# Normalising on ScalarE, statistics spread over an image's steps, and half of the swap issued by ScalarE

## What was changed

VectorE's normalise moves to ScalarE, between the copy of the shared result and the rounding, as an activation with scale and bias (`shift0` = -mean x scale). The direction of the swap from the high partitions to the low ones is issued by ScalarE's queue right behind its high part; SyncE keeps the other one. The aggregation is split: `join_tuples` at step 23 aggregates the first 26 chunks and writes the outcome as one tuple, and `stats_parts` at step 29 aggregates this tuple and the last ones. `scale_of_group` now stands ahead of `take_part`, the sums of the edge rows and `border_of_group` get steps of their own.

```diff
-    AGGR_STEP, SCALE_STEP = NC - 3, NC - 2
+    JOIN_STEP, AGGR_STEP, SCALE_STEP = NC - 9, NC - 3, NC - 2
+    JOINED = JOIN_STEP + BEFORE - NC + 1
...
-                for (i0, i1), (o0, o1) in ((LO, HI), (HI, LO)):
-                    for slot, j, rows in swaps(ch):
-                        k = buf(ch, j)
-                        sp.dma_start(xh[o0:o1, slot:slot + rows, :],
-                                     xn[i0:i1, k:k + rows, :]).then_inc(xh_in[n % 2], 16)
+                for slot, j, rows in swaps(ch):
+                    k = buf(ch, j)
+                    sp.dma_start(xh[HI[0]:HI[1], slot:slot + rows, :],
+                                 xn[LO[0]:LO[1], k:k + rows, :]).then_inc(xh_in[n % 2], 16)
...
                 ins.then_inc(xn_rdy, 1)
+                act.wait_ge(xn_rdy, n + 1)
+                for slot, j, rows in swaps(ch):
+                    k = buf(ch, j)
+                    nc.scalar.dma_start(xh[LO[0]:LO[1], slot:slot + rows, :],
+                                        xn[HI[0]:HI[1], k:k + rows, :]).then_inc(xh_in[n % 2], 16)
...
+            def normalise(n):
+                img, i = divmod(n, NC)
+                if i == 0:
+                    act.wait_ge(norm_rdy, img + 1)
+
+                act.wait_ge(xl_rdy, n)
+                for at, j, rows in taken(img, Chunk(n)):
+                    ins = nc.scalar.activation(xc[:, j:j + rows], ring[:, at:at + rows * W], ACT.Identity,
+                                               bias=shift0[:, 0:1], scale=rstd0[:, 0:1])
+                ins.then_inc(xc_rdy, 1)
...
                 keep_shared(t)
+                if t + 2 < ALL:
+                    normalise(t + 2)
                 if t >= LAG:
                     round_b(t - LAG)
...
+            def join_tuples(img):
+                steps = Steps(stats_chain, STATS_STEPS, img)
+                dve.wait_ge(bn_done, (img - 1) * NC + JOINED)
+                steps.link(nc.vector.bn_aggr(aggr, first_tuples))
+                nc.vector.memset(joined[:, 0:1], float(JOINED * CE))
+                nc.vector.tensor_copy(joined[:, 1:2], aggr[:, 0:1])
+                steps.link(nc.vector.tensor_scalar(joined[:, 2:3], aggr[:, 1:2], float(JOINED * CE), None, ALU.mult))
...
-                steps.link(nc.vector.bn_aggr(aggr, bnt[:].rearrange("p n s -> p (n s)")))
+                steps.link(nc.vector.bn_aggr(aggr, last_tuples if img > 0 else flat))
...
+                if scaling:
+                    scale_of_group(img + 1)
                 for g in parts_at(t):
                     if g < ALL:
                         take_part(g)
                 if t > LAG:
                     add_right(*of(t - LAG - 1))
                 if img + 1 < NB:
-                    if a == AGGR_STEP:
+                    if a == 10:
+                        edge_row(img + 1, 0)
+                    elif a == JOIN_STEP:
+                        join_tuples(img + 1)
+                    elif a == AGGR_STEP:
                         stats_parts(img + 1)
-                    elif a == SCALE_STEP:
-                        scale_of_group(img + 1)
-                if t + 2 < ALL:
-                    dve.wait_ge(xl_rdy, t + 2)
-                    normalise(*of(t + 2))
-                if a == SCALE_STEP and img + 1 < NB:
-                    border_of_group(img + 1)
+                    elif a == NC - 1:
+                        edge_row(img + 1, NC - 1).then_inc(edge_rdy, 1)
+                        dve.wait_ge(edge_rdy, img + 1)
+                        border_of_group(img + 1)
```

More of the change, by code:

```diff
@@ L234, in conv_preact @@
         border_rdy = sem("border_ready")
+        edge_rdy = sem("edge_row_ready")
         prep_done = sem("preparation_done")
@@ L834, in take_borders, with edge_row @@
                 if img > 0:
-                    ins = nc.vector.reduce_sum(colp[:, :, i], edge_columns(at, G), AX.X)
+                    return nc.vector.reduce_sum(colp[:, :, i], edge_columns(at, G), AX.X)
+                return edge_row(img, i) or ins
+            def edge_row(img, i):
+                at, ins = place(img, i), None
                 for edge, (p0, p1), lo in ((0, LO, at), (NC - 1, HI, at + CE - W)):
@@ L922, in link @@
                     dve.wait_ge(self.sem, self.count)
-            STATS_STEPS = 10
+            STATS_STEPS = 12
             def take_part(g):
@@ L931, in take_part @@
                 take_borders(img, i).then_inc(bn_done, 1)
+            flat = bnt[:].rearrange("p n s -> p (n s)")
+            cut = 12 * JOINED
+            first_tuples, joined, last_tuples = flat[:, 0:cut], flat[:, cut - 3:cut], flat[:, cut - 3:12 * NC]
+            def join_tuples(img):
[5 more added lines that the diff above has]
+                steps.link(nc.vector.tensor_scalar(joined[:, 2:3], aggr[:, 1:2], float(JOINED * CE), None, ALU.mult))
             def stats_parts(img):
-                steps = Steps(stats_chain, STATS_STEPS, img)
+                steps = Steps(stats_chain, STATS_STEPS, img, 2)
                 if img > 0:
@@ L946, in stats_of_group @@
                 dve.wait_ge(gath_rdy, img + 1)
-                steps = Steps(stats_chain, STATS_STEPS, img, 1)
+                steps = Steps(stats_chain, STATS_STEPS, img, 3)
                 nc.vector.reduce_sum(st[:, 3:4], psL[:, 0, 4:8], AX.X)
@@ L959, in scale_of_group @@
             def scale_of_group(img):
-                steps = Steps(stats_chain, STATS_STEPS, img, 4)
+                steps = Steps(stats_chain, STATS_STEPS, img, 6)
                 dve.wait_ge(xc_rdy, img * NC)
@@ L975, in border_of_group @@
             def border_of_group(img):
-                steps = Steps(stats_chain, STATS_STEPS, img, 9)
+                steps = Steps(stats_chain, STATS_STEPS, img, 11)
                 steps.link(nc.vector.scalar_tensor_tensor(out=parts6[:, 0, :], in0=counts, scalar=mean0[:, 0:1],
@@ L1046, in _ @@
             link(ins)
+            spare_steps = Steps(stats_chain, STATS_STEPS, 0)
+            spare_steps.link(nc.vector.memset(spare[:], 0.0))
+            spare_steps.link(nc.vector.memset(spare[:], 0.0))
             stats_parts(0)
@@ L1070, in _ @@
                     add_layer0(*of(t - 1))
-                if a == SCALE_STEP and img + 1 < NB:
+                scaling = a == SCALE_STEP and img + 1 < NB
+                if scaling:
                     stats_of_group(img + 1)
@@ L1082, in _ @@
                 if img + 1 < NB:
-                    if a == AGGR_STEP:
-                        stats_parts(img + 1)
-                    elif a == SCALE_STEP:
-                        scale_of_group(img + 1)
-                if t + 2 < ALL:
-                    dve.wait_ge(xl_rdy, t + 2)
-                    normalise(*of(t + 2))
-                if a == SCALE_STEP and img + 1 < NB:
-                    border_of_group(img + 1)
+                    if a == 10:
[3 more added lines that the diff above has]
+                    elif a == AGGR_STEP:
+                        stats_parts(img + 1)
+                    elif a == NC - 1:
+                        edge_row(img + 1, NC - 1).then_inc(edge_rdy, 1)
+                        dve.wait_ge(edge_rdy, img + 1)
+                        border_of_group(img + 1)
             add_layer0(*of(ALL - 1))
```

## The computation

```python
# layer 0: group norm (32 groups of 2 channels), depthwise 3x3, three 64x64 channel mixes
x = x + _L0_conv_ref(_gn(x), depthwise, pointwise, attention, global_attention)
# layer 1: group norm, sign, 3x3 convolution with weights sign(w) * mean|w|
x = x + _L1_conv_ref(_gn(x), L1_conv_w)

def _gn(v, G=32, eps=1e-5):
    g = v.reshape(B_, G, C_ // G, H_, W_)
    m = jnp.mean(g, axis=(2, 3, 4), keepdims=True)
    s = jnp.var(g, axis=(2, 3, 4), keepdims=True)
    return ((g - m) / jnp.sqrt(s + eps)).reshape(v.shape)
```

## The kernel as it stood

| what | value |
|---|---|
| median of 3 runs | 1868.76 us (1866.41 to 1871.59) |
| profiled execution, its time | 1866.56 us |
| profiled execution, its span | 1864.8 us |
| PE busy | 1753.7 us (94%) |
| DVE busy | 1683.8 us (90%) |
| ACT busy | 1078.4 us (58%), 1410 instructions |
| POOL busy | 937.7 us (50%) |
| normalise on DVE (L994) | 262 instructions, 235.9 us |
| high part on ACT (L449) | 262 instructions, 270.7 us |
| signs on ACT (L467) | 270 instructions, 297.6 us |
| swapped rows (xh<-xn), issued by SP | 690 transfers |

### One profiled run, no edit

How to read it: one execution, slowest core, us unless ns; L and a number is a source line. 1 busy time by engine, 2 the same in 40 slices (tenths; PEclk the granted TensorE clock), 3 DMA queues, 4 the chain that set the end, 5 groups by cost and what they waited for, 6 DMA issues and landing times.

```text
span 1864.8 us, 75082 instructions
## 1 busy us (share of the span) xinstructions
PE 1753.7 (94%) x32458; PEld 1341.4 (72%) x32458; DVE 1683.8 (90%) x2525; ACT 1078.4 (58%) x1410; POOL 937.7 (50%) x702
## 2 busy tenths in 40 slices
PE   0499999999999999999999999999999999999997
PEld 0299996856565555765658999689986999766554
DVE  6789999999989999999999999999999999978886
ACT  2166665666556665666656666566655666566664
POOL 1255554555455554555545555455545555555552
PEclk9999999999999999999999999999999999999999
DMA  9758786777777776777767777677777777645554
GB/s 304 187 132 203 201 200 177 201 195 206 181 188 197 200 200 180 199 200 202 201 174 193 206 201 201 175 202 202 202 186 183 202 202 200 156 118 124 123 120 115
DMA packets 333993, 346.86 MB, mean 186 GB/s; under 512 B 27152, under 2 KB 301904, under 8 KB 333664
## 3 DMA queue, kind: packets, MB, share of 16 engines
q1 hardware_dynamic: 324768, 332.94, 69.7%
q10 hardware_dynamic: 8448, 8.39, 1.5%
q0 software_dynamic: 448, 0.73, 0.2%
HBM read 134.95 MB, written 134.22 MB: 144 GB/s over the span
## 4 chain that ended last, share of the span: by engine, by line
PE 82%; DVE 7%; DMA 5%; SPq 4%; issue 1%; ACT 1%; POOL 0%; DVEq 0%; ACTq 0%
PE psA L577 63%; PE psB L577 13%; PE psL L642 3%; DMA xh<-xn 3%; PE psA L662 3%; DMA ring<-in_x 2%; SPq L304 2%; SPq L287 2%; DVE bnt L822 1%; DVE ring L1039 1%; ACT xn L449 1%; DVE psL L1030 1%; DVE smalls L938 1%; DVE xc L994 1%; DVE ring L1014 1%
## 5 line engine op out<-in xcount | busy, mean ns | idle before, releaser
L577 PE MATMUL psA<-xh,W0h 64*64 64x512 f16 (+1 forms) x9216 | 982.5, 377 | 29.1 <-DMA xh<-xn 22.7
L577 PE MATMUL psA<-xl,W0h 64*64 64x512 f16 x9216 | 969.4, 378 | 0.0
L361 POOL TENSOR_TENSOR xl<-xc,xn 128x1024 f16<-128x1024 f32 (+2 forms) x347 | 586.5, 1703 | 663.7 <-ACT xn L449 652.5
L577 PEld LDWEIGHTS psA<-xl,W0h 64*64 64x64 f16 x9216 | 540.5, 107 | 121.6 <-issue 3.8
L577 PE MATMUL psA<-xh,W0l 64*64 64x512 f16 (+1 forms) x4704 | 617.2, 376 | 0.0
L577 PEld LDWEIGHTS psA<-xh,W0h 64*64 64x64 f16 x9216 | 518.0, 106 | 131.0 <-DMA xh<-xn 38.0
L577 PE MATMUL psB<-pk,W 64*64 64x512 f16 (+2 forms) x4944 | 602.0, 362 | 3.3 <-POOL pk L370 2.4
L467 ACT ACTIVATE sg<-ring,smalls 128x1024 f16<-128x1024 f32 (+2 forms) x270 | 297.6, 1107 | 267.7 <-DVE ring L1014 266.4
L370 POOL TENSOR_TENSOR pk<-pk,sg 128x520 f16<-128x520 f16 (+2 forms) x320 | 341.7, 1076 | 203.2 <-ACT pk L475 203.2
L1014 DVE SCALAR_TENSOR_TENSOR ring<-psA,smalls,ring 128x1024 f32<-128x1024 f32 x256 | 328.4, 1283 | 123.5 <-PE psA L662 123.4
L577 PEld LDWEIGHTS psB<-pk,W 64*64 64x64 f16 x4944 | 323.8, 107 | 83.9 <-POOL pk L370 4.0
(11 more groups left out here) (113 smaller groups left out, 892.5 us busy)
## 6 DMA issues: line engine op xcount, KB each, us to landing
out_y<-ring SPq DMA_DIRECT2D x512, 256.0 KB, 3.6
ring<-in_x SPq DMA_DIRECT2D x448, 256.0 KB, 4.0
xh<-xn SPq DMA_DIRECT2D x494, 129.0 KB, 2.8
ring<-in_x SPq DMA_DIRECT2D x16, 512.0 KB, 16.5
ring<-in_x ACTq DMA_DIRECT2D x16, 512.0 KB, 16.1
xh<-xn SPq DMA_DIRECT2D x180, 32.2 KB, 2.4
xh<-xn SPq DMA_DIRECT2D x16, 96.8 KB, 2.2
pk<-in_w1T POOLq DMA_DIRECT2D x2, 144.0 KB, 6.2
```

The source lines that it names most:

```text
L361: ins = nc.gpsimd.tensor_tensor(xl[:, slot:slot + rows, 1:W + 1], xc[:, j:j + rows], xn[:, k:k + rows, 1:W + 1], ALU.subtract)
L577: mm = pe.matmul(bank[out0:out0 + C, c0:c1], weights[src0:src0 + C, :], src[src0:src0 + C, slot:slot + rows, width[0]:width[0] + width[1]] ...
```

## Expected

TensorE was taken to set the steady pace, 6.71 us a chunk, with about 6.4 us lost at each of seven image boundaries. Winning 3.7 us of each, 7 x 3.7 = 26 us, gave 1843 us, range 1826 to 1870.

## Timing with the edit

The kernel now needs 1.6% less time.

| what | before | after |
|---|---|---|
| time, median of 4 runs each | 1867.59 us | 1836.92 us (1835.46 to 1839.21) |
| ratio, 95% interval | | 0.984 [0.9817, 0.9862] |
| span of the profiled execution | 1864.8 us | 1833.6 us |
| mean granted clock of TensorE | 0.994 | 0.997 |

What follows compares the result with a forecast made beforehand.

Steps and rivals of the forecast that it cites:

- 3.7 us of each: At each of seven image boundaries: the part of the 6.4 us lost there that the change was counted on to win.
- Loss at the boundaries, 26 us expected: TensorE, from one image's second chunk to the next's: about 6.4 us lost, of which 3.7 are won, 7 x 3.7 = 26 us.
- That is what the change can win: Seven image boundaries: about 6.4 us lost at each, some 45 us in all, taken as what the change can win.
- The steady chunk that the prediction rested on: Steady stretch within an image: TensorE sets the pace, and ScalarE's high part returns after 6.71 us (999.81 to 1006.52).
- The aggregation cut in two and the earlier scale: VectorE's order ahead of the next image's normalise: two fewer links delay it, so it starts some 2.5 us earlier.
- VectorE's 0.9 us per chunk: VectorE, every chunk: it loses 0.9 us of work, which no longer bounds anything.
- ScalarE at 6.3 us of 6.71: ScalarE per chunk: about 4.2 us of work, normalise about 1.15 more, 1.3 issues of 0.65 to 0.8 us each.
- a high part some 0.4 us later: ScalarE, each chunk: the high part comes some 0.4 us later, which the quicker swap covers.
- the way to the slower side: ScalarE passes TensorE's period: 6.85 us a chunk adds 256 x 0.14 = 36 us, about 1879 us; chance of slower 0.16.
- the microsecond by which the prediction had the rows sooner: Swap: one direction leaves SyncE, whose four issues took 3.23 us, so rows land about a microsecond sooner.

## Afterwards

### Why the prediction was right, and where it was off

The prediction was that TensorE sets the pace in the steady stretch, that 6.4 us are lost at each of seven image boundaries, and that the change wins 3.7 us of each, 26 us in all: 1843 us. Measured were 1836.92 us, 31 us less than before. **The main cause is the wait at the end of each image for the statistics of the next one**, made shorter by spreading them: with the statistics put back as before, and the other two parts kept, the kernel took 1861.7 us, so about 25 of the 31 us hang on them. An image's last three steps, summed over its seven boundaries, take 180.5 us before, 157.0 us after and 180.7 us with the old statistics.

- Loss at the boundaries, 26 us expected: right in the place and close in size, in part by luck. They gave 23.5 us: TensorE's waits for swapped rows there fell from 18.3 to 7.6 us, those for the aggregated statistics from 6.8 us to nothing, and its clock fell to 1.2 GHz behind one boundary in place of four, at 1.7 us each. The prediction named the first of these three, which came to 10.7 us; it took the 3.7 us of each boundary as a share of the whole loss, without a sum that gives it, and named neither the matmul that waits for the statistics nor the clock.
- "That is what the change can win", the boundaries alone: this is the step that failed. Steps within the images and the start gave another 6.0 and 1.7 us in the profiled execution. In some chunks SyncE has four swap issues behind the stores, and TensorE then waits for the rows: outside the boundaries and the start such waits are 2.1 us before and 0.4 us after, so they show 1.7 of the 6.0 us, and the rest isn't traced. With both directions issued by SyncE again the kernel took 1848.49 us; the steps outside the boundaries took 9.1 us more, with 4.7 us of such waits. The steady chunk that the prediction rested on showed no such wait; it comes in some chunks only. The 1.7 us at the start go with a fall of TensorE's clock to 1.2 GHz, which happened there before and not after.
- The aggregation cut in two and the earlier scale, named side by side: far from equal. With the aggregation left undivided the kernel took 1850.66 us (14 to 17 us lost), with the scale late 1839.44 us (3 to 4 us lost). The undivided aggregation costs more than its 1.4 us: at six of the seven boundaries one of the small products behind it then overlaps a subtraction of GpSimd and lasts 1.4 to 1.6 in place of 0.23 us, while TensorE waits for it. The scale was to come some 2.5 us earlier, but one of its small products then meets GpSimd's packing and lasts 1.15 in place of 0.16 us.
- VectorE's 0.9 us per chunk, said to bound nothing: off where statistics stand ahead of the normalise. With the normalise on VectorE and all else changed the kernel took 1844.49 us, so the move is worth 8 to 10 us. The boundaries took 5.8 us more there, and the steps 23 to 25, from the first aggregation on, 4.7 us more, as the normalise stands in VectorE's order behind it.
- ScalarE at 6.3 us of 6.71 and a high part some 0.4 us later: too high. Busy time is 1315.7 / 256 = 5.14 us a chunk, and an issue takes 0.48 us alone, 1.14 us for two, so about 5.8 us. From the copy of the shared result to the high part it is 1102.88 - 1100.69 = 2.19 us after, with a normalise of 1.2 us in between, and was 1006.52 - 1004.38 = 2.14 us before, when ScalarE waited there for VectorE and TensorE; in the mean of the steps 4 to 21 it is 2.22 us after and 2.08 us before. The normalise fills a wait, so the way to the slower side, ScalarE overrunning TensorE's period, stayed shut: a steady chunk takes 6.71 to 6.72 us before and after.

The parts also need each other. The spread statistics alone took 1858.17 us, the other two alone 1861.7 us, 8 and 4 us less than the kernel before on the same chip (1865.84 us), all three together 31 us less. Alone, the statistics put their first aggregation ahead of VectorE's normalise, and the steps 23 to 25 take 5.3 us more. The other two alone bring GpSimd's subtraction for the low part forward, from 5.5 us or more behind step 29's copy of the shared result to 3.2 or 3.3 us, and so into the product that TensorE waits for: it lasts 1.35 in place of 0.23 us at all seven boundaries, and TensorE's waits for the statistics grow from 6.8 to 14.5 us, as much as its waits for swapped rows there shrink (18.3 to 10.8 us). So 7.7 of the 25 us that hang on the statistics are a loss that the other two parts would bring along without them.

The shared swap helped by its issues, not by its transfers. By the page's list of DMA issues, a swap of 129 KB landed 2.8 us after its issue before, and 2.9 us (SyncE) and 3.4 us (ScalarE) after: no transfer became quicker, but four issues in a row, 2.6 to 3.2 us on SyncE, became two on each of two engines. With both directions from SyncE again TensorE's waits at the seven boundaries were 13.1 in place of 7.6 us, 0.8 us each, so the microsecond by which the prediction had the rows sooner was about right. The Trainium skill, "DMA: Bandwidth & Descriptors", section "Issuing engines are not separate DMA queues", says that several issuing engines share the same DMA engines and only save the time of initiating. The traces agree; here that time stood ahead of TensorE.

What stays open: what decides whether the clock falls at the start, and so whether those 1.7 us belong to the change. The second chunk began at 89.0 to 89.6 us in the five profiled kernels in which the clock fell in front of it, and at 86.9 to 87.8 us in the three in which it didn't; which kernels these are doesn't follow the parts.

### What to carry to other kernels

Work that must be done once per image, and on which the next image waits, costs its place in the order more than its busy time: 1.4 us less of aggregation at each of seven boundaries gave 14 to 17 us, since the small products behind it, for which TensorE waits, then came ahead of GpSimd's subtraction and no longer overlapped it. Look for an engine's wait that a moved instruction can fill, as the normalise did on ScalarE, where 1.2 us of work moved the high part by 0.05 to 0.14 us. And when a part is tried alone and gives little, look at what else it brings forward: the statistics gave 8 us alone and 25 us on top of the rest.

### What the runs showed of the hardware

A VectorE product of one column with two inputs in SBUF took 1.15 us in place of 0.16 us at all seven boundaries of the kernel after, each time started 0.03 to 0.04 us behind a GpSimd addition of 1.17 us and ended within 0.02 us of it; with the scale late it took 0.16 us at all seven. The Trainium skill, "SBUF — State Buffer", section "SBUF: two separate sides", says that the two engines share a pair of ports as an exclusive lock, and that a VectorE operation with two SBUF inputs waits for a GpSimd operation that reads SBUF and started first. The rows agree. A product of four columns with one tensor input and a scalar column did the same: with the old statistics and the rest of the change it took 1.35 in place of 0.23 us at all seven boundaries, started 0.25 us behind a GpSimd subtraction of 1.58 us and ended 0.02 us behind it.

TensorE's granted clock fell to 0.50 behind idle stretches of 1.96 and 2.35 us, but not behind one of 3.34 us; a wait's length alone didn't decide it.
